# Graph attention: sums read straight from PSUM with a negated table, sweep ends taken by bank halves

**Profiler page.** How to read it: one execution, slowest core, us unless ns; L and a number is a source line. 1 busy time by engine, 2 the same in 40 slices (tenths; PEclk the granted TensorE clock), 3 DMA queues, 4 the chain that set the end, 5 groups by cost and what they waited for, 6 DMA issues and landing times. The chain is left out here.

```text
span 1295.1 us, 24935 instructions
## 1 busy us (share of the span) xinstructions
PE 1138.3 (88%) x9291; PEld 731.4 (56%) x9291; DVE 1134.6 (88%) x1443; ACT 878.6 (68%) x1142; POOL 66.1 (5%) x59
## 2 busy tenths in 40 slices
PE   3899999999899999899999465599998999999993
PEld 0334444444344444334444153599998998999893
DVE  5998988989889889879898277899999999999996
ACT  4756655555556555445553035799999999999993
POOL 3930000000000000000000004000000000000000
PEclk9999999999999999999999778799999999999997
DMA  8655454535344545334420007102501430241000
GB/s 269 214 168 162 138 168 136 165 120 174 114 159 138 177 126 167 117 115 163 132 82 2 2 1 284 44 2 99 197 33 50 150 146 17 100 180 51 18 2 18
DMA packets 36997, 148.90 MB, mean 115 GB/s; under 512 B 6644, under 2 KB 11380, under 8 KB 30708
## 3 DMA queue, kind: packets, MB, share of 16 engines
q1 hardware_dynamic: 36856, 147.02, 33.8%
HBM read 111.22 MB, written 35.72 MB: 113 GB/s over the span
## 5 line engine op out<-in xcount | busy, mean ns | idle before, releaser
L1138 PE MATMUL psum<-vals,hmat 128*128 128x165 f16 x4096 | 430.4, 236 | 41.9 <-DVE hmat L1204 26.3
L1141 PE MATMUL psum<-vals,mask 128*128 128x132 f16 x2048 | 422.1, 221 | 0.0
L560 DVE TENSOR_TENSOR acc<-psum,acc 128x1024 f32<-128x1024 f32 x256 | 313.2, 1224 | 48.7 <-PE psum L319 36.5
L1138 PEld LDWEIGHTS psum<-vals,hmat 128*128 128x128 f16 x4096 | 316.3, 97 | 53.6 <-DVE hmat L1204 31.3
L319 PE MATMUL psum<-pick,hparts 128*128 128x512 f16 x1024 | 265.1, 381 | 0.8 <-DVE pick L541 0.6
L256 ACT CAST rest_code<-psum 128x512 f16<-128x512 f32 x256 | 151.1, 590 | 161.1 <-PE psum L338 161.1
L350 PE MATMUL psum<-rest_pick,hparts 128*128 128x512 f16 x1024 | 251.4, 379 | 4.4 <-DVE acc L569 4.4
L248 ACT CAST code<-psum 128x512 f16<-128x512 f32 x256 | 150.0, 586 | 134.3 <-PE psum L304 125.3
L1161 ACT ACTIVATE step<-wh,dbig 128x1024 bf16<-128x1024 f32 x200 | 210.6, 1139 | 8.6 <-DVE hmat L1210 8.6
L1161 ACT ACTIVATE step<-srow,dbig 128x1024 bf16<-128x1024 f32 x200 | 210.3, 1138 | 9.0 <-PEq L943 5.8
L1141 PEld LDWEIGHTS psum<-vals,mask 128*128 128x128 f16 x2048 | 203.2, 99 | 0.0
(11 more groups left out here) (142 smaller groups left out, 763.6 us busy)
## 6 DMA issues: line engine op xcount, KB each, us to landing
adjs<-in_adj_t SPq DMA_DIRECT2D x128, 512.0 KB, 3.8
mask_t_dram<-mask_t SPq DMA_DIRECT2D x32, 1024.0 KB, 6.7
mask<-mask_t_dram SPq DMA_DIRECT2D x16, 2048.0 KB, 7.2
srow<-s_dram SPq DMA_DIRECT2D x4, 1024.0 KB, 5.3
wh<-s_dram SPq DMA_DIRECT2D x4, 1024.0 KB, 10.6
out_x<-wh SPq DMA_DIRECT2D x4, 512.0 KB, 3.2
last_row<-rest_code SPq DMA_DIRECT2D x64, 1.0 KB, 2.2
xs<-in_x SPq DMA_DIRECT2D x1, 256.0 KB, 3.0
```

The source lines that it names most:

```text
L560: nc.vector.tensor_tensor(acc_of(u), near_ps[s % 2], acc_of(u), ALU.max).then_inc(maxed, 1)
L1138: nc.tensor.matmul(banks[b][:, k * CH:(k + 1) * CH], m[:, k, b * P:(b + 1) * P], vals[:, c, 2 * a + k, :], start=(c == 0 and k == 0), stop ...
L1141: last = nc.tensor.matmul(banks[b][:, 2 * CH:CO], mask[:, c, b * P:(b + 1) * P], vals[:, c, 2 * a:2 * a + 2, CB:CH], start=False, stop=(c ...
```

**Old kernel.**

| what | value |
|---|---|
| median of three runs | 1296.35 us (1296.34 to 1298.52) |
| profiled execution, own time | 1296.84 us |
| profiled execution, span | 1295.1 us |
| PE busy | 1138.3 us (88%) |
| DVE busy | 1134.6 us (88%) |
| ACT busy | 878.6 us (68%) |
| matmuls with `hmat` (L1138) | 430.4 us, 4096 of 236 ns |
| matmuls with the mask (L1141) | 422.1 us, 2048 of 221 ns |

**Computes.**

```python
Wh = (h @ W).reshape(N, H, D)                       # N=4096, H=4, D=32
s_src = einsum('nhd,hd->nh', Wh, a[0, :, :D])
s_dst = einsum('nhd,hd->nh', Wh, a[0, :, D:])
e = s_src[:, None, :] + s_dst[None, :, :]
e = where(e >= 0, e, 0.2 * e)                       # leaky ReLU
e = where(adj[:, :, None] > 0, e, NEG_INF)
attention = softmax(e, axis=1)
h_prime = einsum('ijh,jhd->ihd', attention, Wh)
x = x + elu(h_prime.reshape(N, H * D))
```

**Patch.** Before, a bank held for each of two heads the sums of both tables under `hmat`, and in 132 further columns the sum of the negative table under the mask; the sums were copied out and subtracted. Now the negative table carries a minus sign, a positive copy of it (`plus`, one for each pair of heads) is multiplied with the mask, and the product is added in PSUM onto the columns of the negative table. The copies to SBUF are gone: VectorE reads PSUM directly in `take`, six operations for each half of four banks, and four operations in `add_up` finish. The last two and the first two chunks of a sweep are done by TensorE half by half: banks 0 to 3 of both chunks, then banks 4 to 7. One more chunk in a sweep is of the mixed kind (15 rather than 14). The elu and the output are apart, and earlier in the sweep.

```diff
-                    for n, t in enumerate((bexp, dexp)):
+                    for n, (t, weight_of) in enumerate(((bexp, WEIGHT), (dexp, -WEIGHT))):
...
-        own = h2t[:, 0:GB * CO].rearrange("p (b e) -> p b e", b=GB)
+        sums_ps = psum[:].rearrange("p (b e) -> p b e", b=GB)[:, :, 0:2 * CH].rearrange("p b (k e) -> p b k e", k=2)
+        plus1 = sb("plus1", [P, NC, 2, CD], F16, scope)
+        plus = [h2t[:, 0:NC * CD].bitcast(F16).rearrange("p (c k e) -> p c k e", c=NC, k=2), plus1[:]]
...
-        MIXED = 14
+        MIXED = 15
...
+        HALF = GB // 2
+        TAKEN = 6
+        PARTS = 2 * TAKEN + 4
...  # TensorE
+                def block_sums(s, c, b):
+                    a, m = s % NP, hmat[(NC * s + c) % NHB]
+                    for k in range(2):
+                        nc.tensor.matmul(banks[b][:, k * CH:(k + 1) * CH], m[:, k, b * P:(b + 1) * P],
+                                         vals[:, c, 2 * a + k, :], start=(c == 0 and k == 0), stop=(c == NC - 1),
+                                         skip_group_check=True)
+                    last = nc.tensor.matmul(sums_ps[:, b, :, CB:CH], mask[:, c, b * P:(b + 1) * P],
+                                            plus[a][:, c], start=False, stop=(c == NC - 1), skip_group_check=True)
+                    if c == NC - 1:
+                        last.then_inc(swept, 1)
+                    elif b == GB - 1:
+                        last.then_inc(hmat_free, 1)
+                def by_halves(s, c):
+                    for half in range(2):
+                        for k in range(2):
+                            if half == 0:
+                                pe.wait_ge(hmat_ready, made(s, c + k))
+                            if c == 0 and k == 0 and s > 0:
+                                pe.wait_ge(summed, PARTS * (s - 1) + TAKEN * (half + 1))
+                            for b in range(half * HALF, (half + 1) * HALF):
+                                block_sums(s, c + k, b)
                 for s in range(NSW):
+                    if s < NP:
+                        pe.wait_ge(plus_ready, s + 1)
+                    by_halves(s, 0)
+                    for c in range(2, NC - 2):
                         pe.wait_ge(hmat_ready, made(s, c))
                         for b in range(GB):
+                            block_sums(s, c, b)
+                    by_halves(s, NC - 2)
...  # ScalarE
-                        if c == 2 and s > 0:
-                            clear(s - 1)
-                        if c == 24 and s % NP == 0 and s > 0:
+                        if c == 16 and s % NP == 0 and s > 0:
                             negative_exp(s // NP - 1)
-                clear(NSW - 1)
...  # VectorE
+                def positive(a):
+                    nc.vector.tensor_scalar(plus[a], vals[:, :, 2 * a:2 * a + 2, CB:CH], -1.0, None, ALU.mult
+                                            ).then_inc(plus_ready, 1)
+                def take(s, half):
+                    a, r = s % NP, slice(half * HALF, (half + 1) * HALF)
+                    before = PARTS * s + TAKEN * half
+                    vec.wait_ge(swept, GB * s + HALF * (half + 1))
+                    if before > 0:
+                        vec.wait_ge(summed, before)
+                    for k in range(2):
+                        typical = mean[:, 2 * a + k, :].unsqueeze(1).to_broadcast([P, HALF, C1])
+                        nc.vector.scalar_tensor_tensor(bsum[:, r, k, :], sums_ps[:, r, k, 2 * C1:CB], 1.0 / THIRD, typical,
+                                                       ALU.mult, ALU.add).then_inc(summed, 1)
+                    nc.vector.tensor_copy(low[:, r], sums_ps[:, r, :, CB + C1:CH]).then_inc(summed, 1)
+                    vec.wait_ge(summed, before + 2)
+                    nc.vector.tensor_tensor(bsum[:, r], bsum[:, r], sums_ps[:, r, :, C1:2 * C1], ALU.add).then_inc(summed, 1)
+                    vec.wait_ge(summed, before + 3)
+                    nc.vector.tensor_tensor(low[:, r], low[:, r], sums_ps[:, r, :, CB:CB + C1], ALU.add).then_inc(summed, 1)
+                    vec.wait_ge(summed, before + 4)
+                    nc.vector.tensor_tensor(bsum[:, r], bsum[:, r], sums_ps[:, r, :, 0:C1], ALU.add).then_inc(summed, 1)
                 def add_up(s, n):
...
                     if n == 0:
+                        ins = nc.vector.tensor_tensor(low[:], low[:], blocks_of(ratio, g)[:, :, heads].unsqueeze(3).to_broadcast(
+                            [P, GB, 2, C1]), ALU.mult)
+                    elif n == 1:
+                        ins = nc.vector.tensor_tensor(bsum[:], bsum[:], low[:], ALU.add)
                     elif n == 2:
                         ins = nc.vector.reciprocal(inv[:], bsum[:, :, :, D])
                     else:
...
+                positive(0)
                 for s in range(NSW):
                     for c in range(NC):
                         make(s, c)
+                        if s == 0 and c == 8:
+                            positive(1)
                         if s > 0:
                             if c == 1:
-                                clear(s - 1)
-                            if 4 <= c < 4 + 2 * PARTS and c % 2 == 0:
-                                add_up(s - 1, (c - 4) // 2)
-                            if c == 28 and s % NP == 0:
+                                take(s - 1, 0)
+                                take(s - 1, 1)
+                            if 6 <= c < 14 and c % 2 == 0:
+                                add_up(s - 1, (c - 6) // 2)
+                            if c == 20 and s % NP == 0:
+                                elu(s // NP - 1)
+                            if c == 23 and s % NP == 0:
                                 output(s // NP - 1)
```

More of the change, by code:

```diff
@@ L862, in factored_attention @@
     N, F, H, D, NC, NG, GW, IW, E = (v[k] for k in ("N", "F", "H", "D", "NC", "NG", "GW", "IW", "E"))
-    wh, h2t, xs, w_ext, gmax = v["wh"], v["h2t"], v["xs"], v["w_ext"], v["gmax"]
+    wh, h2t, xs, w_ext, gmax, psum = v["wh"], v["h2t"], v["xs"], v["w_ext"], v["gmax"], v["psum"]
     mask_dram, out_dram, s_dram = v["mask_dram"], v["out_dram"], v["s_dram"]
@@ L870, in factored_attention @@
     CH = CB + CD
-    CN = 2 * CD
-    CO = 2 * CH + CN
     PIECE = 8
@@ L1026, in _ @@
                     vec.sem_inc(exp_in, 1)
-                    for n, t in enumerate((bexp, dexp)):
+                    for n, (t, weight_of) in enumerate(((bexp, WEIGHT), (dexp, -WEIGHT))):
                         vec.wait_ge(exp_out, n + 1)
-                        nc.vector.tensor_scalar(t[:], t[:], WEIGHT, None, ALU.mult).then_inc(weighted, 1)
+                        nc.vector.tensor_scalar(t[:], t[:], weight_of, None, ALU.mult).then_inc(weighted, 1)
                     vec.wait_ge(weighted, 2)
@@ L1068, in factored_attention @@
         hmat = [sb(f"hmat{i}", [P, 2, IW], F16, scope) for i in range(NHB)]
-        own = h2t[:, 0:GB * CO].rearrange("p (b e) -> p b e", b=GB)
-        own_h = own[:, :, 0:2 * CH].rearrange("p b (k e) -> p b k e", k=2)
-        own_n = own[:, :, 2 * CH:CO].rearrange("p b (k e) -> p b k e", k=2)
+        sums_ps = psum[:].rearrange("p (b e) -> p b e", b=GB)[:, :, 0:2 * CH].rearrange("p b (k e) -> p b k e", k=2)
+        plus1 = sb("plus1", [P, NC, 2, CD], F16, scope)
+        plus = [h2t[:, 0:NC * CD].bitcast(F16).rearrange("p (c k e) -> p c k e", c=NC, k=2), plus1[:]]
         o = spare[:, 2 * IW:2 * IW + GB * F].rearrange("p (b f) -> p b f", b=GB)
@@ L1074, in factored_attention @@
         bsum = sb("bsum", [P, GB, 2, C1], F32, scope)
-        dsum = sb("dsum", [P, GB, 2, CD], F32, scope)
+        low = sb("low", [P, GB, 2, C1], F32, scope)
         inv = sb("inv", [P, GB, 2], F32, scope)
[L1078 to L1082, removed]
+        step_ready, hmat_ready, hmat_free, swept = sem("step_ready"), sem("hmat_ready"), sem("hmat_free"), sem("swept")
+        plus_ready, summed, elu_ready = sem("plus_ready"), sem("summed"), sem("elu_ready")
         neg_ready, neg_exp, o_ready, o_out = sem("neg_ready"), sem("neg_exp"), sem("o_ready2"), sem("o_out")
-        MIXED = 14
+        MIXED = 15
         mixed_to = [c * MIXED // NC for c in range(NC + 1)]
@@ L1100, in blocks_of @@
             return t[:, g * GB:(g + 1) * GB, :]
-        def clear_bank(copy, b):
-            return copy(own[:, b, :], banks[b][:, 0:CO])
+        HALF = GB // 2
+        TAKEN = 6
+        PARTS = 2 * TAKEN + 4
         with nc.Block() as block:
@@ L1129, in _ @@
                 for s in range(NSW):
-                    a = s % NP
-                    for c in range(NC):
+                    if s < NP:
+                        pe.wait_ge(plus_ready, s + 1)
+                    by_halves(s, 0)
+                    for c in range(2, NC - 2):
                         pe.wait_ge(hmat_ready, made(s, c))
-                        m = hmat[(NC * s + c) % NHB]
                         for b in range(GB):
[L1135 to L1147, removed]
@@ L1162, in steps @@
```

(29 more changed lines are left out.)

**Forecast.** The prediction saw no engine with slack and ScalarE nearest to the bound. Seven sweeps shorter by 1.9 us (-13), an end shorter by about 3 and an exposed table (+2.5) were summed to -14 us: 1283 us, between 1274 and 1293.

**Effect.** Faster: a run takes 0.87% less time than it did.

The changed kernel takes 1285.96 us (1285.54 to 1287.43, four runs) against 1297.0 us for the kernel before, measured beside it (1296.34 to 1298.52, four runs): a ratio of 0.9913, 95% interval 0.9901 to 0.9924, so 11.0 us less. The profiled execution took 1286.02 us with a span of 1284.4 us.

What follows compares the result with a forecast made beforehand.

Steps and rivals of the forecast that it cites:

- No engine has slack; ScalarE is nearest to the bound.: Attention sweeps before the change: of 400 us ScalarE is busy 388, VectorE 385, TensorE 382, so ScalarE nearly bounds them.
- A sweep becomes 1.9 us shorter, seven times: -13 us.: Attention sweeps: each falls from 56.5 to about 54.6 us, counted seven times, -13 us in all.
- forecast sweep of 54.6 us: Attention: predicted length of one sweep after the change, 1.9 us less than the 56.5 us before.
- 52.5 us of dense matmuls: TensorE in a sweep: dense chunks of about 1.64 us each make a floor near 52.5 us.
- VectorE's load 53.3: VectorE in a sweep: without copies and old sums, with takes, closing operations and one more mixed chunk, about 53.3 us.
- With halves TensorE should wait at the boundary about as long as before, 1.8 us.: Sweep boundary: each take of 2.4 us outlasts the 1.64 us of matmuls hiding it by some 0.8; wait stays about 1.8.
- Only the first table is exposed, +2.5 us.: New negated tables of 4224 elements, 1.2 to 4.5 us each: only the first adds time, +2.5 us.
- The end shortens by about 3.: After the last sweep: the closing chain of about 9 us shortens by about 3 us.
- The way to the other side,: Takes not overlapping TensorE: boundary 4.8 us instead of 1.8, sweep 57.3, both tables exposed, about 1307 us; slower given 0.10.

**Why the prediction was right, and where its sum was not.**

The forecast was 1283 us, 14 us less, within 1274 to 1293. Measured were 1285.96, 11.0 us less. The direction and the range were right; the terms were not all right. That the sum still came within 3 us is partly luck: the sweeps gave six microseconds less than forecast, while a new table that was priced at 2.5 us cost nothing and the end gave 0.4 us more. (The terms as written, -13, -3 and +2.5, make -13.5.)

**The main cause.** The 10.7 us that the profiled span lost are 7.0 us in the sweeps (from the first to the last matmul with the mask 443.92 us instead of 450.89), 3.4 us in the end behind them, and 0.3 us ahead. The largest part of the 7.0 shown by itself is the work taken from VectorE. With four additions on VectorE that bring its small operations back to about the old amount, and 14 mixed chunks as before, the sweeps took 448.08 us and the kernel 1291.35. With the same 14 mixed chunks and ScalarE's old copies in place of the additions they took 444.09 us and the kernel 1287.74. So VectorE's additions cost 4.0 us, 2.9 of them in the three sweeps that also write out finished rows; this takes ScalarE's copies to cost nothing here, as they did when they were put back alone (443.84 us).

The change also made the work at the boundary longer: two takes of 1.95 us on VectorE instead of two engines copying side by side in 2.27. The alternation by halves hides part of that. With TensorE's plain order put back alone (all eight banks of a chunk, then the next chunk) the kernel took 1292.28 us, and in the profiled execution, the slowest of six, the sweeps took 450.66 us. An undisturbed plain sweep lost only 0.4 us by it; the rest was TensorE's clock, which dropped at four boundaries rather than two. These figures overlap and aren't shares of one sum.

**"No engine has slack; ScalarE is nearest to the bound."** This step was half right. In a plain sweep ScalarE stayed nearest to the bound. Before the change the chain of waits in a plain sweep goes over ScalarE's copies and steps up to 889 us, over VectorE while it adds up, and from 912 us over ScalarE again:

```profile
877.01 1.83 ACT acc L1103 x4
878.84 10.41 ACT step L1161 x10
...
889.35 1.23 DVE hmat L1204
890.58 1.17 DVE dsum L1234
...
894.68 0.62 DVE bsum L1236
...
912.48 13.68 ACT step L1161 x14
...
927.05 3.90 ACT step L1161 x4
```

After the change VectorE hands over sooner, at 895 us, and ScalarE's steps are 62% of that chain instead of 52%, up to the boundary:

```profile
891.58 0.62 DVE bsum L1246
...
895.16 29.28 ACT step L1171 x29
924.45 0.89 issue
925.34 4.26 ACT step L1171 x4
```

With ScalarE's whole old load put back (four copies and the fiftieth step of a sweep) a plain sweep gave back 0.58 of the 0.96 us it had gained; with the copies alone it gave back nothing (443.84 us in all sweeps), because they fit into 3.27 us in which ScalarE stands idle at the boundary. In the sweeps with output it was VectorE's load that counted: ScalarE's made them no longer (57.00 us, 57.32 in the changed kernel), VectorE's did (57.98). So neither engine's busy share, 388 and 385 of 400 us, told which of them a given sweep waits for. How much of the gain the one mixed chunk more brought by itself was not tried, nor what ScalarE's relief alone would have been worth in the kernel before.

**"A sweep becomes 1.9 us shorter, seven times: -13 us."** The term was too large by six: the sweeps gave 7.0 us, 0.96 in a plain one and 1.55 in one with output, while the first became 0.8 us longer. The forecast sweep of 54.6 us also follows from none of the terms given for it (52.5 us of dense matmuls and 1.8 of waiting make 54.3, VectorE's load 53.3). What went is what was expected: TensorE's stalls while VectorE added up, 3.2 us in two sweeps before (worked out from the distances between successive mask matmuls that exceed the usual 0.205 us) and some 11 us in all, are gone, and those around the output fell from 3.4 to 2.5 in a sweep. What was mis-sized is the next step.

**"With halves TensorE should wait at the boundary about as long as before, 1.8 us."** Over two boundaries its stalls grew from 2.8 to 4.7 us, measured in the same way. The takes were shorter than forecast, 1.95 us instead of 2.4, but they started late. The forecast let the first take begin when TensorE was through with the first half, so that 1.64 us of matmuls would hide it. In the trace VectorE came later than that: at the boundary of 931 us TensorE had finished both halves by 931.37, and VectorE began its first take only at 930.83, behind the two matrices (`hmat`) of the next sweep that stand ahead of it in its program. The second of these had waited 0.82 us for a step of ScalarE, the last of 33 that ScalarE had made since 895 us without a pause. So TensorE stood for 1.46 us, at 990 us for 2.15. Only at the boundaries of 877 and 1154 us was VectorE early, and there TensorE's stalls came to 1.0 us. Added up over the seven boundaries, without what the clock cost there, the stalls are 13.4 us after the change and 7.0 before, about the six microseconds that the sum had too many. The 1.8 us put down for a boundary of before was itself too much: five of them had 1.3 to 1.6, two none. A first take moved ahead of the second matrix would test that directly; it was not tried.

**"Only the first table is exposed, +2.5 us."** It cost nothing. It took 1.28 us, at the low end of the 1.2 to 4.5 that were allowed for it, and fell into time in which VectorE waited for the first step of ScalarE anyway, 2.81 us before the change and 0.64 after.

```profile
819.81 1.28 DVE L1215 TENSOR_SCALAR acc<-vals 128x4224 f16<-128x4224 f16 x1 [0.90 <-PEq L941]
821.72 1.23 DVE L1205 TENSOR_TENSOR hmat<-step,mask 128x2048 f16<-128x2048 bf16 x1 [0.64 <-ACT step L1171]
```

**"The end shortens by about 3."** It shortened by 3.4 us (20.54 to 17.15 from the start of the last matmul with the mask), close to the forecast.

**The way to the other side,** takes that don't overlap with TensorE at all, 1307 us, didn't come; but the run with the plain order, 1292.28 us, shows that more than half of the gain depends on the order of the chunks.

**What to carry to other kernels.**

When several engines are each over 95% busy, don't credit a change with what it takes from the busiest: put each engine's old load back alone and see which one returns the time. Read it stage by stage: here the total of the sweeps stayed at 444 us with ScalarE's load, while plain sweeps were longer by 0.58 us, because other sweeps were shorter and a drop of the clock was gone. When work moves to a boundary between stages, check in the trace when the engine that does it gets there, by its own program order, and not only when its input is ready. And if the change lengthens a wait of TensorE, look at the granted clock behind that wait before anything else.

**What the runs showed of the hardware.**

- TensorE's granted clock fell to 0.50, the 1.2 GHz level, after short waits: with the plain order it waited 2.15 us, did half a chunk in 0.97 us, waited 0.89 us, and then ran 6 us at half speed. In the changed kernel a wait of 2.15 us at 988 us was followed by no drop, while waits of the same size (2.2 us at most) at 1099 and 1211 us were; the drop in the last sweep cost 1.2 us of 54.4, while the sweep behind the drop at 1102 us (granted clock 0.51 for 3.4 us) took 54.32 us, no longer than its undisturbed neighbours. The kernel before has one drop too, at 1214 us (0.57 over 4 us), behind a single wait of 2.08 us. The clock fell after pairs and after single waits, then, but not after each.
- VectorE copies 462 float32 per partition in 393 ns out of SBUF and in 630 ns out of PSUM. The Trainium skill, "VectorE: DVE Perf Modes", section "Why PSUM operands drop a tier", says that VectorE has a single read port to PSUM, so that float32 from there stays at one element a cycle. These two numbers agree with that.
- Multiplying 4224 float16 by a constant, out of a strided table in runs of 66, took 1.28 us, as much as 4096 contiguous ones in the first layer (1.24 us).
